# Dummy matmuls split into groups, and one Pool subtraction placed behind the first normalised tiles, in an attention and mixture-of-experts kernel

## The edit

The 13 dummy products at the start become 9, and three groups of 2 follow, each behind a wait: for the variance, for the inverse root and for the shift. The Pool's subtraction for the low part of the K weights waits for the two normalised tiles that DVE writes.

```diff
-        WARM_START, WARM_Y = 13, 3
+        WARM_START, WARM_STEP, WARM_Y = 9, 2, 3
...
             inverse_root(0)
+            pool.wait_ge(y_front, 2)
             pool.wait_ge(wkH_ready, 1)
             nc.gpsimd.tensor_tensor(wL[:, :, D_MODEL:2 * D_MODEL], w_att[:, :, D_MODEL:2 * D_MODEL],
                                     wH[:, :, D_MODEL:2 * D_MODEL], ALU.subtract).then_inc(wkL_ready, 1)
...
             pe.wait_ge(zeroed, 1)
             warm(WARM_START)
+            pe.wait_ge(ln_var, 1)
+            warm(WARM_STEP)
+            pe.wait_ge(ln_rstd, 1)
+            warm(WARM_STEP)
+            pe.wait_ge(shift_ready, 1)
+            warm(WARM_STEP)
             pe.wait_ge(mats_in, 16)
             turn(y_sb, 0, BANK_TURNED_Y, halves(y_front, y_back, 0), yT_psum, wide=True)
             warm(WARM_Y)
```

## What the kernel has to compute

```python
def layernorm(x):
    m = x.mean(-1, keepdims=True); v = x.var(-1, keepdims=True)
    return (x - m) / sqrt(v + 1e-5)

def attention(x):                       # 16 heads of 16
    Q, K, V = relu(x @ Wq.T + bq), relu(x @ Wk.T + bk), x @ Wv.T + bv
    Q, K = Q * exp(-pos / n), K * exp(-pos / n)
    Z = 1 / (Q @ K.sum(tokens) + 1e-6)
    return (Q @ (K.T @ V)) * Z @ Wo.T + bo

def experts(x):                         # 32 experts, 96 wide
    comb = top-8 softmax weights of x @ gate_w.T, normalised to sum 1
    return sum_e comb[:, e] * ((silu(x @ gate_e) * (x @ up_e)) @ down_e)

x = x + layernorm(attention(layernorm(x)))
x = x + layernorm(experts(layernorm(x)))
```

## Where the time went without the edit

| what | value |
|---|---|
| median of 3 runs | 264.0 us (263.04 to 264.29) |
| the profiled execution's own time | 264.43 us |
| its span | 262.5 us |
| TensorE busy (matmuls) | 249.6 us, 95% of the span |
| DVE busy | 168.6 us, 64% |
| ScalarE busy | 127.9 us, 49% |
| Pool busy | 127.5 us, 49% |
| chain that ended last, TensorE's share | 75% |
| mean granted clock of TensorE | 0.992 |

### One profiled run, no edit

One profiled execution on the slowest core, in us unless ns is written; L12 is line 12 of the kernel. 1 busy time (PEld: TensorE's weight loads), 2 busy tenths in 40 slices (PEclk: granted clock), 3 DMA queues, 4 the chain that ended last, 5 costly groups with the idle time before them and its releaser, 6 DMA issues.

```text
span 262.5 us, 3776 instructions
## 1 busy us (share of the span) xinstructions
PE 249.6 (95%) x1162; PEld 203.3 (77%) x1162; DVE 168.6 (64%) x354; ACT 127.9 (49%) x251; POOL 127.5 (49%) x114
## 2 busy tenths in 40 slices
PE   7799989998899899999999999999999999999991
PEld 2588869886687688888888888888888888888881
DVE  3775898465689866376656657876555665545646
ACT  3453346443554565466355464635545445455432
POOL 2311250231665665633755755566564665665712
PEclk9799999999999999999999999999999999999999
DMA  6999900058000000000000940110000000000002
GB/s 198 343 421 433 423 30 0 2 153 176 1 0 4 0 0 0 2 0 0 0 0 14 224 96 2 35 48 0 0 0 0 0 0 0 0 0 0 0 2 80
DMA packets 7453, 17.64 MB, mean 67 GB/s; under 512 B 1232, under 2 KB 4432, under 8 KB 6672
## 3 DMA queue, kind: packets, MB, share of 16 engines
q1 hardware_dynamic: 7440, 17.48, 20.5%
HBM read 16.29 MB, written 1.18 MB: 67 GB/s over the span
## 4 chain that ended last, share of the span: by engine, by line
PE 75%; DVE 11%; DMA 4%; issue 3%; ACT 2%; POOL 2%; SPq 1%; DVEq 0%; POOLq 0%; ACTq 0%
PE psum L399 43%; PE psum L388 27%; DMA turned<-comb_rows 3%; DVE glu L1068 2%; DVE stats L900 2%; PE psum L414 2%; DVE x_sb L933 2%; DVE glu L1072 1%; POOL rstd L326 1%; SPq L297 1%; DMA x_sb<-in_x 1%; PE psum L572 1%; DMA comb_rows<-combT 1%; ACT glu L752 1%; DVE y_sb L980 1%
## 5 line engine op out<-in xcount | busy, mean ns | idle before, releaser
L331 POOL TENSOR_TENSOR guL<-w_raw,guH 128x512 fp32r<-128x512 f32 x48 | 62.4, 1299 | 89.4 <-ACT guH L721 89.4
L399 PE MATMUL psum<-zH,guH 128*128 128x512 f32 x192 | 75.9, 395 | 1.4 <-POOL guL L331 1.4
L399 PE MATMUL psum<-zH,guL 128*128 128x512 f32 x192 | 74.8, 390 | 0.0
L758 ACT CAST split<-glu 128x512 fp32r<-128x512 f32 x48 | 29.8, 620 | 83.7 <-DVE glu L1072 74.2
L388 PE MATMUL psum<-split 128*128 128x512 f32 x270 | 68.7, 390 | 1.4 <-ACT split L758 1.4
L335 POOL TENSOR_TENSOR split<-w_raw,split 128x256 fp32r<-128x256 f32 x47 | 52.7, 1121 | 15.7 <-ACT split L726 15.7
L388 PEld LDWEIGHTS psum<-split 128*128 128x128 f32 x270 | 50.5, 188 | 12.5 <-POOL split L335 1.8
L399 PE MATMUL psum<-zL,guH 128*128 128x512 f32 x192 | 59.2, 389 | 0.0
L1062 DVE TENSOR_TENSOR split<-glu,split 128x512 fp32r<-128x512 f32 x48 | 33.2, 692 | 27.9 <-ACT split L758 27.7
L399 PEld LDWEIGHTS psum<-zH,guH 128*128 128x128 f32 x192 | 36.0, 188 | 9.9 <-issue 1.9
L399 PEld LDWEIGHTS psum<-zL,guH 128*128 128x128 f32 x192 | 36.0, 188 | 7.6
(11 more groups left out here) (106 smaller groups left out, 197.2 us busy)
## 6 DMA issues: line engine op xcount, KB each, us to landing
w_raw<-in_ffn_w SPq DMA_DIRECT2D x6, 1536.0 KB, 16.5
x_sb<-in_x SPq DMA_DIRECT2D x4, 256.0 KB, 3.9
w_att<-in_w_qkvo SPq DMA_DIRECT2D x4, 256.0 KB, 5.1
turned<-comb_rows SPq DMA_DIRECT2D x8, 128.0 KB, 4.7
turned<-comb_rows SPq DMA_DIRECT2D x4, 256.0 KB, 5.5
kv<-comb_rows SPq DMA_DIRECT2D x8, 128.0 KB, 4.8
kv<-comb_rows SPq DMA_DIRECT2D x4, 256.0 KB, 5.3
out<-att SPq DMA_DIRECT2D x8, 128.0 KB, 1.8
```

Source lines behind the costliest of these rows:

```text
L331: nc.gpsimd.tensor_tensor(guL[:, j, :], w_raw[:, c, 0:GU], guH[:, j, :], ALU.subtract).then_inc(guL_ready, 1)
L399: mm = nc.tensor.matmul(dst, a, right[second], start=start and n == 0, stop=stop and n == last)
L758: nc.scalar.copy(gluH[:, j, :], glu[:, j, :]).then_inc(gluH_ready, 1)
```

## Timing with the edit

The kernel needs nearly the same time, 0.44% less.

The changed kernel takes 263.06 us (median of 20 runs, 262.08 to 264.11) against 264.04 us of the kernel before (20 runs, 262.61 to 265.46): 0.98 us less. The ratio, estimated over all the runs and not the quotient of the two medians (0.9963), is 0.9956 with a 95% interval of 0.9938 to 0.9974. The profiled execution took 262.28 us, with a span of 260.4 us and a mean granted clock of 0.998.

A forecast was written before the change was run, and what follows sets the result against it. The prediction took a chain from the load of x to the normalised tiles to bound the head, then mostly TensorE. Freed shift and kept clock, less the wait for low parts, gave 1.6 us: 262.4 us, range 261.3 to 263.5 us.

The forecast's parts named there:

- the likeliest case given: Whole kernel: faster by over 0.5%, chance 0.58, against 0.37 for within and 0.05 for slower.
- the term for the clock: Second term, at the head: at full clock the first tile's products take 1.7 us instead of about 2.8 us.
- the 1.6 us carried to the end: Net gain taken from the first tile's 1.5 to 2.3 us and expected to reach the kernel's end.
- The shift set free: First term, at the head: with the Pool's subtraction moved back, shift, tiles and transposes come about 1.0 us earlier.
- What takes some back: First products also need K and V low parts, so they start at 9.0 to 9.8 us instead of 10.26 us.
- The clock kept by the dummies: Dummy groups fill TensorE's idle gap from 6.5 to 8.2 us, keeping full clock through the transposes.
- Nothing later is tied to a fixed time: Behind the head: no later work waits for a fixed time, so 1.6 us carries to the end.

## Afterwards

### Why the prediction was right or wrong

**The main cause.** The change makes the kernel faster because TensorE keeps its full clock (2.4 GHz) at the head, where the kernel before falls to half (1.2 GHz) in some executions and not in others. Of four traces of the kernel before, two were granted half at the first K and V products (2.27 us for four of them) and reached the store of the first batch's expert weights at 52.31 and 52.36 us; two kept the full clock (1.27 and 1.28 us) and reached it at 50.77 and 50.82 us. All four traces of the changed kernel kept it and reached the store at 50.33 to 50.78 us. So the clock is worth about 1.5 us where it was lost (52.34 less 50.80 us), and about 0.3 us of the gain is left where it was not (50.80 less 50.53 us, the mean of the changed kernel's four). The mean of the four stores is 1.04 us earlier after the change (51.57 and 50.53 us), near the 0.98 us between the medians of 20 runs; that the clock was lost in just half of four traces is chance, so the fit is no proof.

The mean granted clock of the timed runs points the same way. Of eleven traces, four of each kernel and one of each of three variants, the six without half clock ahead of the last 4 us have a mean of 0.993 to 0.998, the five with it 0.984 to 0.992. Of 35 timed runs of the kernel before, 24 lie at 0.992 or below; of 32 of the changed kernel, 10. The mean does not say where in a run the half clock stood, so these are not the shares that lost it at the head.

**The forecast as a whole.** 262.4 us with a range of 261.3 to 263.5 us was forecast, and 263.06 us was measured: in the range, and in the forecast direction. But the likeliest case given, faster by over 0.5%, did not come: the measured gain is 0.44% (a ratio of 0.9956). Measured once more, the changed kernel took 263.65 us against 264.26 us, outside the range, with a ratio of 0.9977 whose interval (0.9954 to 1.0001) just reaches no change. So the wide range carried the forecast as much as its sum did.

**The step that failed** is the size of the term for the clock, and with it the 1.6 us carried to the end, of which 0.98 and 0.61 us were measured. The forecast took the lost clock of the one trace as a cost of every execution. The runs showed it to be a cost of some: two of four traces.

**The shift set free.** Shift, tiles and transposes were to come about 1.0 us earlier. The shift shortened from 1.22 to 0.17 us as forecast, and the transposes came 0.74 us earlier (7.50 against 8.24 us); the last dummies, forecast to delay nothing, held them a little, since with the Pool's wait alone, and so no dummies right ahead of them, they came at 7.21 us. Where the clock is kept, this term is worth little at the products: they start at 9.48 to 9.87 us in the four traces of the changed kernel, and at 9.79 and 9.86 us in the two traces of the kernel before that kept the clock, with the shift blocked. Where the clock is lost, it is worth more. In one trace with the Pool's wait, only 9 dummies and no groups, the shift was free and the clock was lost; the products started at 9.60 us and the store came at 51.51 us, 0.8 us earlier than in the traces of the kernel before that lost the clock. The median of that kernel is still that of the kernel before (ratio 1.0012, 0.9983 to 1.004), which keeps the clock in some executions.

**What takes some back.** That the moved Pool subtraction might hold the V weight split was right: in three of the four traces of the changed kernel the V subtraction stood 1.65 or 1.66 us beside the Pool's instead of 0.69 us. In the remaining one, whose products start at 9.87 us, it was the V weights' late landing. In each the products start 0.10 or 0.11 us behind the end of the V subtraction, which took the place of the shift as the thing that sets the start. With the Pool's wait alone it was the cast of the V weights that stood beside the Pool, 1.32 us instead of about 0.4 us. The Trainium skill, in "SBUF — State Buffer", section "SBUF: two separate sides", says that VectorE and GpSimd hold their shared ports exclusively, an instruction of VectorE with two SBUF inputs included when GpSimd reads SBUF. Both rows agree: the shift and the V subtraction each stood about a microsecond longer beside the Pool.

**The clock kept by the dummies.** That the full clock would hold came out in all four traces. That it is the groups of dummies that hold it is borne out only where 9 dummies stand at the start: in one trace with the Pool's wait and 9 dummies, but no groups, TensorE was idle for 2.13 us and the clock was lost, and 8 of 12 runs had a mean granted clock of 0.992 or below. With the Pool's wait alone the 13 dummies of before and the earlier transposes leave 0.31 us idle, the products ran at full clock in the one trace, the median was 0.9971 (0.9945 to 0.9997) of the time before, and 1 of 12 runs had such a mean. With the groups alone the products ran at full clock in the one trace as well, but the median was 0.9994 (0.9968 to 1.0019) and 7 of 12 runs had it. So the groups are not shown to add anything to the Pool's wait, and as the intervals overlap, which part alone is worth more is not settled. One trace of each can't settle it: the kernel before, too, keeps the clock in two of four.

**Nothing later is tied to a fixed time.** This held in the first trace of either kernel: 1.96 us earlier at the store, 2.16 us at a point at 160 us. But the time behind the head varies by itself. Two traces of the changed kernel whose stores are 0.31 us apart differ by 1.21 us the other way at that point, since the last load of the spread expert weights took 6.35 us in one and 7.85 us in the other. The kernel before shows the same (6.38 to 7.18 us).

### What to carry to other kernels

Before a cost that hangs on TensorE's clock is put into a forecast, take several traces of the same kernel: one trace shows one outcome, and what the timed runs gain lies nearer to the mean over executions. Here shortening or filling the idle stretch ahead of the first products worked against the bad outcome and hardly sped up the good one. Measure each part of a change alone: the Pool's wait without the groups measured as well as the whole. When an instruction of the Pool is moved off one instruction of DVE, look which DVE instruction it stands beside next, and whether that one now releases the products.

### What the runs showed of the hardware

One program is granted different clocks at the same place. The 13 dummies of the kernel before took 5.19, 5.26, 5.70 and 5.73 us in four traces; where they were through earlier, the idle stretch behind them was longer (1.87 and 1.84 us against 1.45 and 1.49 us), and only there was half granted afterwards. The dummies are of one length, so where they were through earlier the clock had risen earlier among them. The clock record of each trace bears this out: it begins with the rise to full, at 5.70 and 5.84 us in the two traces that lost the clock again and at 6.74 and 6.87 us in the two that kept it. In the changed kernel's four traces the rise stands at 4.31, 5.52, 6.80 and 7.11 us, and all kept the clock, the two with an early rise too. The Trainium skill, in "TensorE: Matmul & The Clock Gate", section "What's actually happening", says that the monitor behind the clock runs freely and does not start anew with a kernel, so that the place of the change differs between runs; the four traces agree.

The granted clock of a window can't be read before its first change. The windows of the kernel before read 1.00 from 2.0 to 5.5 us, but of the 13 dummies that took 5.19 us there the weight loads follow 0.43 us apart up to 5.43 us, and three of the same took 1.49 us where 0.50 was granted and 0.81 us where 1.00 was. The durations say half, until shortly before the dummies end; the clock record has no entry ahead of the first rise, at 5.70 us.

The last load that spreads the expert weights, of the same size each time, took 6.35 to 8.01 us from issue to landing in eleven traces. Half clock followed in four of them, in which that load took 6.84, 7.18, 7.85 and 8.01 us; in one with 7.39 us it did not. In nine of the eleven the point of the chain at about 160 us came 98.3 to 98.5 us behind that landing, with half clock in between or without it.
